# Attention and gated feed-forward on 8 cores: attention's product with the values moved between slots, first tiles and last unit handled in another order

## The edit

The constants: `LATE` goes from 7 to 11 and with it the slots of `p_times_v` and `OUTS_OF` and the entries of `EXPS_FIRST`; ScalarE divides in units 1 to 14 (before in 1 to 10 and 12 to 14), VectorE in unit 15, GpSimd in unit 0 alone; the blocks of the modulation weights are used at other slots, the last of them in slot 14 and not 15; four extra transposes follow tile 0 in place of three after tile 1. The layer norm's third tile is written in two halves, and the transposes of its second half wait for that half alone. VectorE makes the high part of the first key weights. In slot 1 ScalarE adds the halo's bias to unit 2's scores behind its weight splits and the first result's high part, and VectorE does one split and unit 2's merge and maximum ahead of the pending rope sums and splits.

```diff
 MOD_KINDS = [1, 0, 2, 5, 3, 4]
 CA, SA, GA, GB, SB, CB = (KT * i for i in range(6))
-MOD_USED = {2: [0], 3: [1, 2], 4: [3], 5: [4, 5], 6: [6], 8: [7, 8], 9: [9, 10], 10: [11, 12], 14: [13, 14], 15: [15]}
+MOD_USED = {2: [0], 3: [1, 2], 4: [3, 4], 5: [5, 6], 6: [7], 8: [8, 9], 9: [10, 11], 10: [12, 13], 14: [14, 15]}
 MOD_SLOT = {b: u for u, blocks in MOD_USED.items() for b in blocks}
 MOD_BUFS = 4
 MOD_LOADS = {u: [b for b in MOD_SLOT if u == (MOD_SLOT[b - MOD_BUFS] + 1 if b >= MOD_BUFS else 0)] for u in range(UNITS)}
-ACT_NORMS = [*range(1, 11), *range(UNITS - 4, UNITS - 1)]
-NORM_FIRST = (1, 2, 7, 8)
+ACT_NORMS = range(1, UNITS - 1)
+NORM_FIRST = (1, 2, 11, 12)
 SOONER = (UNITS - 2, UNITS - 1)
-WARM_UP = (8, 7, 3, 6)
-LATE = 7
+WARM_UP = (8, 7, 4, 6)
+XHAT_COLS = [[slice(0, D)], [slice(0, D)], [slice(0, D // 2), slice(D // 2, D)]]
+LATE = 11
 EXPS_FIRST = (0, 1, 2, LATE, LATE + 1)
...
         m_late_s = [sem(f"mod_late_loaded{i}") for i in range(MOD_BUFS)]
         wk0_s = [sem(f"wk0_loaded{i}") for i in range(KT)]
         w_in = [sem(f"w_loaded{i}") for i in range(STAGES)]
-        wk0_used, wk0_hi, wk0_lo, pool_lo = sem("wk0_used"), sem("wk0_hi"), sem("wk0_lo"), sem("pool_lo")
+        wk0_used, wk0_first, wk0_hi, wk0_lo, pool_lo = sem("wk0_used"), sem("wk0_first"), sem("wk0_hi"), sem("wk0_lo"), sem("pool_lo")
         w_hi, w_lo, w_free = sem("w_hi"), sem("w_lo"), sem("w_free")
...
             for t in range(TILES):
                 pe.wait_ge(ln_norm, t + 1)
                 for k in range(KT):
+                    if t == TILES - 1 and k == KT // 2:
+                        pe.wait_ge(ln_norm, t + 2)
                     last = nc.tensor.transpose(ln_banks[k][:, t * P:(t + 1) * P], xhat[:, t, k * P:(k + 1) * P], ident[:])
                     if t == TILES - 1:
                         last.then_inc(ln_tr, 1)
-                for _ in range(WARM_UP[2] if t == 1 else WARM_UP[3] if t == 2 else 0):
+                for _ in range(WARM_UP[2] if t == 0 else WARM_UP[3] if t == 2 else 0):
                     nc.tensor.transpose(pY1[:, 0:P], ident[:], ident[:])
             for k in range(KT):
-                pe.wait_ge(wk0_hi, k + 1)
+                if k:
+                    pe.wait_ge(wk0_hi, k)
+                else:
+                    pe.wait_ge(wk0_first, 1)
                 pe.wait_ge(ln_hi, k + 1)
                 for w_part, h_part in ((0, 0), (1, 0), (0, 1)):
                     if w_part:
...
             for t in range(TILES):
                 act.wait_ge(ln_off, t + 1)
-                nc.scalar.activation(xhat[:, t, :], xs[:, t, :], ACT.Identity, bias=mv[:, t, 2:3], scale=mv[:, t, 3:4]
-                                     ).then_inc(ln_norm, 1)
+                for at in XHAT_COLS[t]:
+                    nc.scalar.activation(xhat[:, t, at], xs[:, t, at], ACT.Identity, bias=mv[:, t, 2:3], scale=mv[:, t, 3:4]
+                                         ).then_inc(ln_norm, 1)
             def keys_hi(k):
                 at = slice((k % 2) * 512, (k % 2) * 512 + 512)
                 act.wait_ge(wk0_s[k], 16)
                 nc.scalar.copy(wr[:, k // 2, 0, at], stage[:, k // 2, at]).then_inc(wk0_hi, 1)
-            keys_hi(0)
             for k in range(KT):
                 act.wait_ge(ln_tr, k + 1)
                 act.wait_ge(mod_one, k + 1)
...
                     act.dma_start(b12_two[:].bitcast(F32), b12_out).then_inc(b_two, 16)
                     act.dma_start(b3row[:], b3_in.broadcast_to([P, D])).then_inc(b3_s, 16)
                 if u == 1:
-                    drop_missing(2)
                     result_hi(0)
                 for n in behind:
                     split(n)
+                if u == 1:
+                    drop_missing(2)
                 if u == UNITS - 3:
                     act.wait_ge(b_lo, 1)
                     act.dma_start(b12_out.rearrange("i (r c) -> r i c", r=BROWS), b12_hl[:].bitcast(F32)).then_inc(b_out, 16)
...
             def recip(u):
                 dve.wait_ge(u_exp, u + 1)
                 nc.vector.reciprocal(rs[:, u % 2, :], sums[:, u % 2, :]).then_inc(u_rsum, 1)
+            def normalise(u):
+                dve.wait_ge(u_rsum, u + 1)
+                nc.vector.tensor_tensor(pr[:, u % 2], pr[:, u % 2], rs[:, u % 2, :].unsqueeze(2).to_broadcast([P, G, P]),
+                                        ALU.mult).then_inc(u_norm, 1)
             def result_lo(u):
                 dve.wait_ge(u_ohi, u + 1)
...
             def keys_lo(k):
                 at = slice((k % 2) * 512, (k % 2) * 512 + 512)
-                dve.wait_ge(wk0_hi, k + 1)
+                if k == 0:
+                    dve.wait_ge(wk0_s[0], 16)
+                    nc.vector.tensor_copy(wr[:, 0, 0, at], stage[:, 0, at]).then_inc(wk0_first, 1)
+                    dve.wait_ge(wk0_first, 1)
+                else:
+                    dve.wait_ge(wk0_hi, k)
                 nc.vector.tensor_tensor(wr[:, k // 2, 1, at], stage[:, k // 2, at], wr[:, k // 2, 0, at], ALU.subtract).then_inc(wk0_lo, 1)
             dve.wait_ge(c_row, 1)
...
                 if u == 0:
                     rope_add(to_add.pop(0))
                 if u in SOONER:
-                    ahead = UNITS - 1 - u
-                    for b in MOD_USED[u][:ahead]:
+                    for b in MOD_USED.get(u, ())[:1]:
                         late_block(b)
                     recip(u)
-                    for b in MOD_USED[u][ahead:]:
+                    if u == UNITS - 1:
+                        normalise(u)
+                    for b in MOD_USED.get(u, ())[1:]:
                         late_block(b)
                 split(SPLITS[u][0])
                 jobs = list(SLOT_JOBS[u])
...
                 for name in jobs:
                     take(name)
                 if u == 1:
                     result_lo(0)
+                    split(behind.pop(0))
+                    merge(2)
+                    row_max(2)
+                    p_lo(1)
                 for name in to_add:
                     rope_add(name)
                 to_add = []
                 for n in behind:
                     split(n)
-                if u == 1:
-                    merge(2)
-                    row_max(2)
-                    p_lo(1)
                 if u == UNITS - 4:
                     dve.wait_ge(b_hi, 1)
                     nc.vector.tensor_tensor(b12_hl[:, 1, :], b12_sq[:], b12_hl[:, 0, :], ALU.subtract).then_inc(b_lo, 1)
-                if u == UNITS - 1:
+                if u == UNITS - 2:
                     dve.wait_ge(mod_late_done, 4 * KT)
                     nc.vector.tensor_scalar(modc[:, CB:CB + KT], modc[:, CB:CB + KT], 1.0, None, ALU.add).then_inc(mod_one, 1)
...
                 for i, name in enumerate(SLOT_JOBS[u]):
                     if name[0] != "V":
                         sines(name)
-                    if u == 11 and i == 0:
-                        normalise(u)
-                if u not in (0, 11) and u not in ACT_NORMS:
-                    normalise(u)
                 for n in SPLITS[u]:
                     if n in POOL_SPLITS:
                         split(n)
```

## What the kernel has to compute

```python
h = layernorm(x) * (1 + ca) + sa              # sa, ca, ga, sb, cb, gb = silu(c) @ wmod
q, k, v = rope(h @ wq), rope(h @ wk), h @ wv  # 32 query heads, 8 key/value heads of 128
scores = (q @ k.T) * 128**-0.5                # masked: i - 128 < j <= i
x = x + ga * (softmax(scores) @ v @ wo)       # |ga|, |gb| at least 0.25, sign kept
h = layernorm(x) * (1 + cb) + sb
x1, x2 = split(h @ w12.T + b12)
out = x + gb * ((silu(x1) * x2) @ w3.T + b3)  # x: (2, 1024, 512), all in f32
```

## The kernel as it stood

| | |
|---|---|
| three runs | 214.62, 217.11, 237.6 us (median 217.11) |
| the profiled execution | 215.14 us, span 213.5 us on core 6, the slowest |
| spans of the cores | 212.0 to 213.5 us, granted clock 0.997 to 1.000 |
| PE, PEld busy | 203.9 us (95%), 180.0 us (84%) |
| DVE, ACT, POOL busy | 171.9 us (81%), 153.9 us (72%), 75.8 us (36%) |
| chain that ended last | PE 74%, ACT 8%, issue 5%, DVE 4%, DMA 4% |
| HBM | 155 GB/s over the span |

### One profiled run, no edit

The page is one execution under the profiler, slowest core; times in us unless marked ns, Lnnn a source line. Parts: engine busy times, 40 slices in busy tenths (PEclk is TensorE's granted clock), DMA queues, the critical chain, the costliest instruction groups (busy, mean ns, idle before and its releaser), DMA issues.

```text
span 213.5 us, 4517 instructions; the slowest of 8 cores (212.0 to 213.5 us)
## 1 busy us (share of the span) xinstructions
PE 203.9 (95%) x1223; PEld 180.0 (84%) x1223; DVE 171.9 (81%) x312; ACT 153.9 (72%) x365; POOL 75.8 (36%) x82
## 2 busy tenths in 40 slices
PE   6788999999989999999999999999999999999994
PEld 3587898999958898999999999999998887787783
DVE  4569999978779987996868988886897988896644
ACT  2456998988968969787799779767779879623210
POOL 3310247245343544426153353537241315221400
PEclk9999999999999999999999999999999999999998
DMA  6899689358443724855643238372246625000002
GB/s 105 291 262 342 253 293 268 132 141 258 161 141 107 237 101 149 237 157 165 213 142 126 98 107 290 118 276 108 96 150 220 194 98 132 0 2 0 3 2 98
DMA packets 12382, 33.48 MB, mean 157 GB/s; under 512 B 1595, under 2 KB 2371, under 8 KB 12358
## 3 DMA queue, kind: packets, MB, share of 16 engines
q1 hardware_dynamic: 9376, 27.80, 39.7%
q10 hardware_dynamic: 2982, 5.40, 8.6%
HBM read 32.65 MB, written 0.54 MB: 155 GB/s over the span
## 4 chain that ended last, share of the span: by engine, by line
PE 74%; ACT 8%; issue 5%; DVE 4%; DMA 4%; SPq 1%; POOL 1%; ACTq 0%; DVEq 0%; POOLq 0%
PE pP L341 7%; PE pP L340 7%; PE pP L339 7%; PE pS L425 6%; PE pY L479 6%; PE pY L481 6%; PE pY L485 6%; DMA stage<-weight_pieces 4%; PE pTr L450 3%; PE pAv L441 3%; PE pAv L439 3%; PE pAv L438 3%; PE pP L597 2%; ACT wr L684 1%; PE pP L375 1%
## 5 line engine op out<-in xcount | busy, mean ns | idle before, releaser
L1273 POOL TENSOR_SCALAR_AFFINE_SELECT pm<-pT 128x512 fp32r<-128x512 f32 x32 | 33.2, 1039 | 67.2 <-ACT pT L715 45.7
L910 DVE TENSOR_TENSOR wr<-stage,wr 128x1024 fp32r<-128x1024 f32 x43 | 54.2, 1265 | 2.2 <-ACT wr L684 1.8
L684 ACT CAST wr<-stage 128x1024 fp32r<-128x1024 f32 x44 | 46.1, 1055 | 0.2
L339 PE MATMUL pP<-hT,wr 128*128 128x256 f32 (+1 forms) x128 | 38.0, 297 | 0.0
L341 PE MATMUL pP<-hT,wr 128*128 128x256 f32 (+1 forms) x128 | 37.0, 289 | 0.0
L340 PE MATMUL pP<-hT,wr 128*128 128x256 f32 (+1 forms) x128 | 37.0, 289 | 0.0
L724 ACT ACTIVATE pr<-pS,mx 128x128 f32<-128x128 f32 x64 | 22.7, 368 | 4.4 <-DVE mx L953 4.1
L1285 POOL TENSOR_TENSOR rB<-rB,tabQ 128x512 f32<-128x512 f32 x16 | 21.2, 1330 | 9.9 <-ACT rB L695 9.8
L339 PEld LDWEIGHTS pP<-hT,wr 128*128 128x128 f32 x128 | 24.4, 191 | 0.1
L340 PEld LDWEIGHTS pP<-hT,wr 128*128 128x128 f32 x128 | 24.4, 191 | 0.0
L341 PEld LDWEIGHTS pP<-hT,wr 128*128 128x128 f32 x128 | 24.4, 190 | 0.0
(11 more groups left out here) (236 smaller groups left out, 480.7 us busy)
## 6 DMA issues: line engine op xcount, KB each, us to landing
stage<-weight_pieces SPq DMA_DIRECT2D x44, 512.0 KB, 4.2
mod_first<-wmod_blocks SPq DMA_DIRECT2D x8, 256.0 KB, 9.3
mod_late<-wmod_blocks ACTq DMA_DIRECT2D x8, 256.0 KB, 4.3
mod_more<-wmod_blocks ACTq DMA_DIRECT2D x8, 256.0 KB, 6.1
stage<-weight_pieces SPq DMA_DIRECT2D x4, 256.0 KB, 9.5
xs<-x_tiles SPq DMA_DIRECT2D x3, 256.0 KB, 2.8
grow<-gate_rows ACTq DMA_DIRECT2D x1, 512.0 KB, 5.6
tabK<-rope_tables SPq DMA_DIRECT2D x1, 384.0 KB, 11.2
```

The lines of the kernel that those rows point to most:

```text
L339: nc.tensor.matmul(o, hi_l, hi_r, start=start, stop=False, skip_group_check=True)
L684: nc.scalar.copy(wr[:, n % RING, 0, :], stage[:, n % STAGES, :]).then_inc(w_hi, 1)
L910: nc.vector.tensor_tensor(wr[:, n % RING, 1, :], stage[:, n % STAGES, :], wr[:, n % RING, 0, :], ALU.subtract).then_inc(w_lo, 1)
L1273: nc.gpsimd.affine_select(out=pm[:, part], in_=pT[:, part], compare_op=op, fill=0.0, base=0, pattern=[[0, G], [sign, P]], channel_multipli ...
```

## A guess before measuring

The prediction took TensorE to bound the kernel from 22.5 us to the last product. Its terms, -0.2 - 0.6 + 0.3 - 0.2 = -0.7 us, from 215.7 us gave 215.0 us, range 212.8 to 217.6.

## Timing with the edit

| | before | after |
|---|---|---|
| median of 22 runs each | 214.88 us | 215.98 us |
| profiled execution, span | 215.14, 213.5 us | 215.87, 214.1 us |
| spans of the cores, mean | 212.71 us | 213.46 us |
| PE, DVE, ACT, POOL busy | 203.9, 171.9, 153.9, 75.8 us | 202.5, 170.9, 154.8, 72.9 us |

A forecast was written before the change was run, and what follows sets the result against it.

The forecast's parts named there:

- TensorE is the bound: From 22.5 us to the last product: TensorE 95% busy, only 1.4 us of listed waits for the change to take.
- The term for slot 11: Slot 11: loses two filler products, ScalarE gains a normalisation beside three casts; exponentials and normalisation come first, charged 0.3 us.
- The normalisation of unit 11 on ScalarE: Slot 11: ScalarE's added normalisation, 4 times 0.40 us, counted within the 0.3 us charged for that slot.
- Slots 7 to 10: Units 6 to 9 have their product in the next slot, expected without new waits, as units 0 to 5 had.
- the strongest way to slower: Masks or normalised tiles too late in each of slots 7 to 10: 4.8 us more, about 220.0 us; slower by over 2%: 0.07.
- The tail of slot 1: Middle of the kernel: new order at the end of slot 1 may remove about half of 1.2 us of waits.
- The front: Kernel start: first key-weight cast goes from ScalarE to VectorE, first block's products start some 0.4 us sooner; 0.2 us off.
- The end: Unit 15, at the kernel's end: VectorE in place of GpSimd takes off 0.2 us.

## Looking back

### Why the prediction was wrong

The forecast was 215.0 us and no change beyond 2%, from a sum of -0.7 us; measured were 215.98 us against 214.88 us before, ratio 1.0046 with an interval of 1.0033 to 1.0059. The time lay in the range, the sign of the difference was wrong. That the time came within 1.0 us of the forecast is luck in part: the forecast started from 215.7 us for the kernel before, 0.8 us too much.

Slot u is here the time from the first scores matmul of unit u to that of unit u+1.

The main cause: moving the switch of the product with the values from unit 7 to unit 11 costs 2.4 us in slots 12 and 13, and the gains elsewhere, 1.8 us, don't pay for it. With that switch alone put back the changed kernel took 0.995 of the time before (0.9924 to 0.9975); with that switch alone moved, the old kernel took 1.0197 (1.0145 to 1.0248), and slots 12 and 13 grew from 15.6 to 19.0 us, some 1.1 us of it because GpSimd still normalised unit 11. The settings around the switch (which slots take their exponentials and results first) moved with it and were not tried one by one.

- **TensorE is the bound: right before, wrong for slots 12 and 13 after.** It was read from a busy share of 95% and a short list of waits. But the switch moves 4.1 us of TensorE's work out of slot 11 into slot 7, while ScalarE's 21.5 us of work in slots 11 to 13 stays. TensorE's own work there falls from 26.98 to 22.86 us, and the chains among ScalarE, VectorE and GpSimd need 25.2 us. The room was small before, too: the scores of unit 14 began 0.15 to 0.22 us after the exponentials that they wait for had ended, where 0.14 us passes when they do wait. A list of waits shows nothing of this.
- **The term for slot 11, +0.3 us, is the step that failed.** It said that slot 11 loses its two filler products and gains a normalisation, and that this costs little because exponentials and normalisation come first there. It priced the order within the slot, and not ScalarE's work against the shorter slot: three casts of 1.06 us, two pairs of copies of 1.2 us, exponentials of 1.4 us, a normalisation of 1.3 us and the high parts, some 9 us against 7.28 us. Measured: +1.13 us in slot 12 (a projection waits 0.85 us for the rope sum that frees its bank) and +1.24 us in slot 13 (scores wait 1.07 us for the exponentials of the unit before).
- **What the loss is made of.** In the traces 1.55 us of the 2.4 us is that unit 12's exponentials began later after its scores, 7.5 us in place of 6.0, behind copies of ScalarE, a sine of GpSimd and a rope sum and a merge of VectorE; 0.81 us is that from there to unit 14's scores it took 10.4 us in place of 9.6, with ScalarE busy 9.7. That ScalarE's list in slot 11 is what counts is argued, not shown: with one of the three casts moved to slot 10, slots 12 and 13 took 17.96 us in place of 17.95, as a subtraction of VectorE moved with it and held up unit 11's exponentials.
- **The normalisation of unit 11 on ScalarE was booked as a cost; it was none.** With it back on GpSimd the kernel took 1.0109 of the time before, in place of 1.0046, and slots 12 and 13 took 19.0 us in place of 17.95: GpSimd's operation held up three small operations of VectorE and through them a rope sum. With those moved out of slot 11 as well, the two slots took 17.8 us, and GpSimd's next sine took 2.2 us in place of 1.5.
- **Slots 7 to 10: right.** The product one slot sooner made no wait that the list shows; slot 9 grew by 0.20 us. Together with slot 11 they cost 0.17 us; in the strongest way to slower, 4.8 us were to be lost in them.
- **The tail of slot 1: the mechanism was right, the size was not.** Half of 1.2 us was expected, 0.6 us. With the tail alone the old kernel became 0.9939 (0.9911 to 0.9967) of itself, slot 2 shorter by 1.4 us and slot 3 longer by 0.4, so 1.0 us net; in the whole change the two slots gave 1.24 us. The list of waits showed 0.7 us for the masked tile in slot 2, but the slot took 10.20 us and then 8.58 us for the same products: the matmul in question began 1.09 us after the one ahead, where 0.23 us is the usual distance, and other gaps, of 0.16 us, stand in no list. Two things brought the masked tile sooner: VectorE's low part of it came 1.5 us earlier, and GpSimd's mask took 0.64 us in place of 1.50, as it no longer began within a weight subtraction of VectorE.
- **The front, -0.2 us: not to be seen.** Unit 0's scores began at 38.06 us before and 37.90 us after; over the profiled runs of eight kernels this start lies between 37.90 and 38.84 us, with no order by kernel, and within one run the cores differ by 1.6 us and more. It goes with the cast of the fourth piece of the first weights, which waits for its DMA: in the changed kernel's run it began at 17.68 us on core 5, where unit 0's scores began at 36.99, and at 20.14 us on core 0, where they began at 38.68.
- **The end, -0.2 us: right in direction, measured -0.41 us** from unit 15's scores to the end. VectorE normalised unit 15 in 0.69 us, GpSimd had taken 1.37 us. The change also moved the last modulation block out of slot 15, and no run parts the two; the four other kernels with both took 41.04 to 41.07 us there, the two with neither 41.44 and 41.51.

### What to carry to other kernels

Where the bound engine's work is moved out of a stretch, compare what the other engines have to do in that stretch with the length that is left, and not only the order of their lists; 95% busy says nothing of the stretch that the change makes shorter. Here 21.5 us of ScalarE's work in 22.9 us of TensorE's was too tight, though in 27.0 us it had not shown, and neither had 21.2 us in 25.0 us around the same switch at unit 7. Before work is moved, look at how long a tile had been ready when it was used, and not only at the waits: 0.15 to 0.22 us here. Count the hand-overs too: work taken off the fullest engine and given to another in the same chain won nothing. Compare two traces of a software pipeline by the distance from a stage's start to its next, since a list of waits hides the short ones. A change of many parts hides its gains: the new order in slot 1 alone gave 0.9939 of the time before.

### What the runs showed of the hardware

Tiny operations of VectorE can take as long as GpSimd's large ones. VectorE works out the gates in three small operations. The second, 128 x 8 elements, took 0.17 us in the changed kernel, and 1.01 us in the kernel before, where GpSimd's normalisation ended at 149.11 us and it at 149.14; with that normalisation back on GpSimd in the changed kernel all three in a row took 0.75, 0.89 and 1.20 us and each ended within 0.03 us of GpSimd's operation. The eight cores agree, and in all eight kernels a gate operation that took over 0.2 us ended within 0.03 us of one of GpSimd's. It goes the other way too: GpSimd's sine took 2.21 us in place of 1.3 to 1.5 us when it began within a subtraction of VectorE with two SBUF inputs, and ended 1.14 us after that. The Trainium skill, page "SBUF — State Buffer", section "SBUF: two separate sides", says that the two engines share one pair of ports under an exclusive lock, for which an operation of VectorE with two SBUF inputs or in a two-port mode competes with GpSimd's, and that whichever starts first holds it for the whole instruction, while the other fully blocks. The trace agrees, by the ends that coincide; what it cost here went by what was left of the other engine's operation and not by the size of one's own.
